# Broadcasting dt*u with one fp32 matmul per group over half the channels, in pairs, with the groups of a step reordered

## Chip, cores and metric

The kernel runs on one NeuronCore of a Trainium2 chip. The metric is the device time of one execution in microseconds (us), lower is better.

## What is computed

Input x has shape (8, 56, 56, 64). Three parts follow one another; the middle one is what the change touches.

```python
x = relu(sum over 32 paths of bottleneck(x) + x)      # 1x1 to 4 channels, 3x3, 1x1 back to 64
t = x as 8 rows of 3136 tokens;  t = t + core(layernorm(t))
t = t + ffn(layernorm(t))                             # 8 experts, the best 2 of each token

def mamba(x):                                         # core: forward, and backward on the flipped row
    xs, z = split(x @ in_proj.T)                      # 128 channels each
    u  = silu(causal_conv4(xs) + conv_b)
    dt = softplus((u @ x_proj.T)[:16] @ dt_proj.T + dt_proj_b)
    h  = scan over tokens: h = exp(dt * A) * h + dt * B * u      # 128 channels x 16 states
    y  = (sum over states of h * C + u * D) * silu(z)
    return y @ out_proj.T
```

## The kernel before, in words

**Steps and groups.** Each of the 8 rows is cut into 7 chunks of 448 tokens (`CH`), and each chunk is scanned in both directions: 14 steps a row, 112 steps in all. The scan has 128 x 16 pairs of channel and state; a step works them off in 16 groups of 128 partitions, a group being 8 channels times 16 states. Group p of a step is n = 16 * step + p; there are 1792 groups.

**One group.** ScalarE makes the decay exp(dt * A) in place in a tile of dt (`dA`, L850, in `dtb`). TensorE spreads dt*u of the 8 channels over the 128 partitions (`pick_du`, L678) into one of three PSUM banks. VectorE multiplies by B (`weigh_b`, L1003) and scans (`scan`, L1013), GpSimd multiplies by C (`by_c`, L1159), and TensorE gathers the states of four groups into y (`gather_y`, L691). `pick_du(n)` waits for scan n-3, whose bank it takes.

**dt and dt*u.** Some slots before a step, GpSimd ends softplus (`soft_dt`, L1180) and multiplies dt by u (`part`, L1188). `part` then cuts off the upper 16 bits twice (L1192), so that three bf16 numbers add up to the fp32 one; the pick of a group is three bf16 matmuls over 128 channels that add up in PSUM. dt itself is written to DRAM by SyncE (`put_dt`, L541) and read back four times, each time 32 channels broadcast to 16 states (`spread_dt`, L548, 896 KB): `dtb[0]` to `dtb[3]`, four groups each. A tile `dtb[j]` is filled once the previous step has scanned the groups in it (wait at L546).

**Order of work.** Every engine runs its own program in order, written out by a loop over slots n. A slot is one group of the scan, and other work is put at slots by tables: `STEP_AT` for a step's own stages, `A_AT` and `F_AT` for the convolution of a later chunk (matmuls L719 and L726, outputs taken by ScalarE at L881 and by VectorE at L1035), `E_AT` for the feed-forward part (L742, L892). A slot below is counted from group 0 of its step. The loops say, slot by slot:

- TensorE: pick of the slot, then the jobs of the bank `MB` (`misc_job`), then the jobs of two rotating banks (`ring_job`; a job waits until the output of the last but one is taken), then gathers, transposes, down projections.
- ScalarE: first the decay of the group six slots ahead (`decays_to(n + AHEAD)`; put off in slots of the feed-forward bursts), then the outputs that it takes for the ring. In steps with odd numbers the third convolution (16 ring jobs of L726 and L881) begins at slot -8 and is spread to slot 5; a burst of the feed-forward part begins at slot 8.
- SyncE: DMAs in the order of the slots, each with its waits.

Convolution and feed-forward work repeat every 32 slots, so two steps make a period.

Of the kernel before, what the change touches and what calls it, by code (L numbers as in the profile page):

```python
# [20 lines left out]
CH = ROWS * WW  # L21
# [7 lines left out]
DI, DS, DR, TAPS = 128, 16, 16, 4  # L29
# [16 lines left out]
RH = 6  # L46
# [12 lines left out]
          "last": [144, 160, 176, 192, 208, 224, 240]}  # L59
LAST = NB * STEPS  # L60
END = NB * G
STEP_AT = {'fetch_xw': -27, 'x': -20, 'silu_u': -20, 'dt': -17, 'soft_in': -17, 'bb': -12, 'copy_bb': -11, 'cc': -10, 'copy_cc': -9, 'z': -5, 'soft_le': -17, 'soft_ym': -17, 'soft_log': -15, 'soft_dt': -14, 'part0': -14, 'part1': -12, 'part2': -3, 'put_dt': -10, 'spread0': -5, 'spread1': -2, 'spread2': -2, 'spread3': 1, 'skip': 8, 'gather0': 9, 'gather1': 13, 'gather2': 15, 'gather3': 19, 'gate': 19, 'out_proj': 21, 'add_out': 21}
UP_AT = (0, 0, 1, 1, 2, 2, 3, 3, 8, 8, 9, 9, 10, 10, 11, 11)
DOWN_AT = (5, 7, 12, 15)
PAIR_AT = (3, 7, 12, 14)
# [5 lines left out]
E_AT = {'mean': 1, 'square': 2, 'var': 2, 'power': 4, 'normed': 4, 'tokens_T': 9, 'logits': 10, 'compare': 12, 'places': 13, 'lead': 13, 'ask': 16, 'weigh': 19, 'share': 19, 'weights': 21, 'weight_parts': 21, 'parts': 25, 'fold': 49, 'out': 53}  # L71
E_LAST = {'mean': 1, 'square': 2, 'var': 2, 'power': 4, 'normed': 4, 'tokens_T': 9, 'logits': 10, 'compare': 12, 'places': 13, 'lead': 13, 'ask': 16, 'weigh': 19, 'share': 19, 'weights': 21, 'weight_parts': 21, 'parts': 25, 'fold': 49, 'out': 53}
EXPERTS = 24
def chunk_of(k):
    k = k % STEPS
    return k // 2 if k % 2 == 0 else NCH - 1 - k // 2
# [6 lines left out]
def build(nc, T):  # L83
    ctx = ExitStack()
    with ctx:
        def sb(name, shape, dt=F32):
            return ctx.enter_context(nc.sbuf_tensor(name, shape, dt))
# [15 lines left out]
        pick = sb("pick", [128, DS, 128], BF16)  # L103
        gather = sb("gather", [128, 56])
        half_pow = sb("half_pow", [128, 82])
        w1 = sb("w1", [C, 128])
# [14 lines left out]
        skip = [sb(f"skip{d}", [DI, 128]) for d in range(2)]  # L121
        decay = [sb(f"decay{d}", [128, DS]) for d in range(2)]
# [17 lines left out]
        u = sb("u", [DI, 2, CH])  # L140
        zy = sb("zy", [DI, 2, CH])
        sp = sb("sp", [128, 3, CH])
        dux = sb("dux", [128, 2, 2, CH])
        duz = sb("duz", [128, 2, CH], BF16)
# [236 lines left out]
        dtb_in = [sem(f"dtb_in{j}") for j in range(4)]  # L381
# [154 lines left out]
        with nc.Block() as block:  # L536
            @block.sync
            def _(sp_):
# [124 lines left out]
            def _(pe):  # L663
# [4 lines left out]
                        pe.wait_ge(s, count)  # L668

                def pick_du(n):  # L670
                    k, i = n // DS, n % DS
# [15 lines left out]
                def gather_y(b):  # L687
                    k, j = b // 4, b % 4
                    pe.wait_ge(hc_ok, 4 * b + 4)
                    for q in range(4):  # L690
                        last = MM(ps[YB][32 * q:32 * q + 32, 0:CH], gather[:, 24 - 8 * j:56 - 8 * j],  # L691
                                  hc[:, (4 * b + q) % 8, :], start=False, stop=(j == 3), skip_group_check=True)
                    last.then_inc(y_acc, 1)

# [120 lines left out]
                    last.then_inc(dn, 1)  # L815

                for n in SLOTS:
                    if 0 <= n < END:
                        pick_du(n)
                    for q in misc_in.get(n, []):  # L820
                        misc_job(q)
                    for q in ring_in.get(n, []):
                        ring_job(q)
                    for kk in steps_at(n, "skip"):
                        skip_y(kk)
                    for j in range(4):
                        for kk in steps_at(n, ("gather0", "gather1", "gather2", "gather3")[j]):
                            gather_y(4 * kk + j)
                    for kk in steps_at(n, "out_proj"):
                        out_proj(kk)  # L830
                    for it, m in now("A", "z_T", n):
                        fold_z(it, m)
                    for it, i in now("E", "down", n):
                        down(it, i)

            @block.scalar
            def _(act):
# [5 lines left out]
                        act.wait_ge(s, count)  # L843

                def dA(n):
                    k, i = n // DS, n % DS
                    if i % 4 == 0:
                        act.wait_ge(dtb_in[i // 4], 16 * (k + 1))
                    a = dtb[i // 4][:, i % 4, :]
                    A.activation(a, a, ACT.Exp, scale=decay[k % 2][:, i:i + 1]).then_inc(a_ok, 1)  # L850

                def decays_to(n):
                    while decays[0] <= min(n, END - 1):
# [53 lines left out]
                def soft_in(kk):  # L907
                    act.wait_ge(m_ps, misc_made("dt", kk))
                    if kk:
                        act.wait_ge(dt_out, 16 * kk)  # L910
                        act.wait_ge(dx_ok, 3 * (kk - 1) + 1)
# [72 lines left out]
            def _(dve):  # L984
# [19 lines left out]

                def scan(n):
                    k, i, d = n // DS, n % DS, (n // DS) % 2
                    bank = ps[BU[n % 3]][:, 0:CH]
# [5 lines left out]
                    V.tensor_tensor_scan(rev(hs[:, n % RH, :], d), rev(dtb[i // 4][:, i % 4, :], d), rev(bank, d),  # L1013
                                         state[:, d, i:i + 1] if k % STEPS >= 2 else zeros[:, :], ALU.mult, ALU.add).then_inc(h_ok, 1)

                def gate(k):
# [122 lines left out]
            def _(pool):  # L1139
# [42 lines left out]
                def part(kk, a):  # L1182
                    x = dux[:, kk % 2]
                    if a == 0:
                        pool.wait_ge(dt_ok, kk + 1)
                        if kk >= 2:
                            pool.wait_ge(bu_ps, DS * (kk - 1))
                        P_.tensor_tensor(x[:, 0, :], sp[:, 1, :], u[:, kk % 2, :], ALU.mult).then_inc(dx_ok, 1)  # L1188
                    else:
                        pool.wait_ge(dx_ok, 3 * kk + a)  # L1190
                        out = x[:, 1, :] if a == 1 else duz[:, kk % 2, :]
                        P_.tensor_tensor(out, x[:, a - 1, :], top(x[:, a - 1, :]), ALU.subtract).then_inc(dx_ok, 1)  # L1192

                def remainder(it, a):
                    if a == 1:
# [66 lines left out]
                for n in SLOTS:  # L1262
# [12 lines left out]
                    for a in range(3):  # L1275
                        for kk in steps_at(n, ("part0", "part1", "part2")[a]):
                            part(kk, a)
# [104 lines left out]
```

## Time and profile before

| what | value |
|---|---|
| three runs | 4772.58, 4791.32, 4798.36 us; median 4791.32 |
| profiled execution: span from its first to its last instruction | 4797.6 us |
| its own time | not marked among the three; the highest of them lies 0.8 us above the span |
| mean granted TensorE clock | 0.962 |
| busy share of the span | TensorE 88%, VectorE 82%, GpSimd 82%, ScalarE 69% |
| scans | 1792 on VectorE at 1.14 us |
| two steps in the middle of the span | 78.8 us |

A busy share is an average; every engine also stands still at waits for the others. Engines: PE is TensorE, PEld its weight load, DVE VectorE, ACT ScalarE, POOL GpSimd, SPq SyncE's queue. The instructions of one line can be counted: the scans stand in the order of the groups, so the scan that starts at 2070.17 us is group 7 of step 46, and the one at 2090.78 us group 15 of that step.

### The profile page before, as it was taken

To read this page: it belongs to the slowest core of one execution; us is meant where nothing else is said; L and a number is where in the kernel's file an instruction comes from. 1 tells how busy PE (TensorE), PEld (TensorE's weight loads), DVE (VectorE), ACT (ScalarE), POOL (GpSimd) and SP (SyncE) were. 2 spreads that over 40 slices of the span, in tenths; PEclk is the share of its full clock that TensorE was granted. 3 is DMA by queue.
4 is the path that set the end of the run, shared out by engine and by line. 5 is a ranking of instruction groups with operands and counts; after the bars stand their busy time and mean duration, and the time that the engine had idled before them with its cause. 6 is when DMAs were issued, how large, how long until landed. Compare 5 with 4: busy or idle time off the path is not lost.

```text
span 4797.6 us, 69755 instructions
## 1 busy us (share of the span) xinstructions
PE 4237.6 (88%) x21206; PEld 1777.2 (37%) x21206; DVE 3946.8 (82%) x5617; ACT 3314.4 (69%) x5382; POOL 3935.2 (82%) x5162
## 2 busy tenths in 40 slices
PE   3677888999999999999989999999999999888887
PEld 1333333333333333333333333333333333333332
DVE  2388888888988888888898989898888888898782
ACT  1455566777777777777767777777777777776675
POOL 1378788889888888898988888889898888898872
PEclk9798999999999999999999999999999999999898
DMA  3457655666656565666666656566656655554430
GB/s 80 107 132 164 150 137 131 141 138 138 143 134 141 138 136 135 140 139 136 141 137 140 146 131 143 132 146 139 141 135 141 140 139 138 134 119 118 98 74 5
DMA packets 255529, 623.06 MB, mean 130 GB/s; under 512 B 105268, under 2 KB 170676, under 8 KB 255028
## 3 DMA queue, kind: packets, MB, share of 16 engines
q1 hardware_dynamic: 255156, 618.60, 56.3%
q8 instruction: 171, 2.80, 0.3%
q14 instruction: 202, 1.65, 0.1%
HBM read 540.85 MB, written 77.65 MB: 129 GB/s over the span
## 4 chain that ended last, share of the span: by engine, by line
PE 37%; POOL 23%; DVE 15%; issue 11%; DMA 8%; ACT 5%; SPq 0%; DVEq 0%; POOLq 0%; ACTq 0%
PE ps L678 9%; POOL hc L1159 8%; PE ps L742 6%; DVE hs L1013 5%; DMA dtb<-dt_scratch 5%; DVE ps L1003 4%; PE ps L691 3%; PE ps L802 3%; PE ps L719 3%; DVE tmpd L1073 2%; ACT hg L892 2%; POOL h L1199 2%; PE ps L813 2%; POOL sp L1172 2%; POOL yw L1259 2%
## 5 line engine op out<-in xcount | busy, mean ns | idle before, releaser
L1159 POOL TENSOR_TENSOR hc<-hs,cb 128x448 f32<-128x448 f32 x1792 | 2026.0, 1137 | 443.9 <-DVE hs L1013 240.7
L1013 DVE TENSOR_TENSOR_SCAN hs<-dtb,state,ps 128x448 f32<-128x448 f32 x1536 | 1754.1, 1142 | 85.6 <-issue 1.1
L1003 DVE TENSOR_TENSOR ps<-ps,bb 128x448 f32<-128x448 f32 x1792 | 1098.4, 613 | 464.3 <-PE ps L678 462.6
L850 ACT ACTIVATE dtb<-dtb,decay 128x448 f32<-128x448 f32 x1792 | 1092.0, 658 | 153.1 <-DMA dtb<-dt_scratch 151.1
L678 PE MATMUL ps<-dux,pick 128*128 128x448 bf16 x3584 | 1036.9, 371 | 114.2 <-DVE hs L1013 102.4
L892 ACT ACTIVATE hg<-ps,be 128x448 f32<-128x448 f32 x896 | 524.1, 631 | 416.5 <-PE ps L742 416.2
L678 PE MATMUL ps<-duz,pick 128*128 128x448 bf16 x1792 | 643.1, 359 | 0.0
L678 PEld LDWEIGHTS ps<-dux,pick 128*128 128x128 bf16 x3584 | 282.7, 100 | 812.9 <-issue 444.1
L742 PE MATMUL ps<-xn,we 64*128 64x448 f32 x1792 | 575.5, 595 | 8.6 <-ACT hg L892 5.4
L881 ACT ACTIVATE rz<-ps,bnb 128x448 f32<-128x448 f32 x448 | 281.4, 628 | 258.5 <-PE ps L726 258.1
L691 PE MATMUL ps<-hc,gather 128*32 128x448 f32 x3584 | 444.7, 565 | 0.0
L813 PE MATMUL ps<-hg,we 128*64 128x448 f32 x1792 | 398.1, 565 | 49.9 <-issue 40.1
L726 PE MATMUL ps<-h,w 96*128 96x448 bf16 x896 | 287.9, 373 | 89.7 <-DVE acc L1035 43.8
L1013 DVE TENSOR_TENSOR_SCAN hs<-dtb,zeros,ps 128x448 f32<-128x448 f32 x256 | 292.2, 1141 | 13.6 <-issue 0.7
L1035 DVE SCALAR_TENSOR_TENSOR acc<-ps,nb,acc 128x448 f32<-128x448 f32 x392 | 265.3, 677 | 38.1 <-PE ps L726 36.0
L802 PE MATMUL ps<-ident,rz 128*112 128x128 f32 x1792 | 285.4, 289 | 8.6 <-DVE res L1047 4.8
L964 ACT ACT_TABLE_LOAD x225 | 288.7, 1283 | 4.0
L742 PEld LDWEIGHTS ps<-xn,we 64*128 64x128 f32 x1792 | 194.7, 187 | 242.5 <-ACT hg L892 115.4
L802 PEld LDWEIGHTS ps<-ident,rz 128*112 128x112 f32 x1792 | 212.1, 140 | 177.5 <-issue 89.3
L678 PEld LDWEIGHTS ps<-duz,pick 128*128 128x128 bf16 x1792 | 175.2, 98 | 191.7 <-issue 16.8
L1259 POOL TENSOR_TENSOR yw<-yw 128x448 f32<-128x448 f32 x168 | 199.0, 1185 | 43.4 <-DVE yw L1093 42.7
L813 PEld LDWEIGHTS ps<-hg,we 128*64 128x64 f32 x1792 | 116.1, 138 | 267.2 <-issue 235.9
(171 smaller groups left out, 6260.3 us busy)
## 6 DMA issues: line engine op xcount, KB each, us to landing
dtb<-dt_scratch SPq DMA_DIRECT2D x448, 896.0 KB, 6.7
slab<-h_scratch SPq DMA_DIRECT2D x168, 290.0 KB, 8.2
dt_scratch<-sp SPq DMA_DIRECT2D x112, 224.0 KB, 1.9
h_scratch<-h2p SPq DMA_DIRECT2D x168, 112.0 KB
h<-h_scratch SPq DMA_DIRECT2D x56, 336.0 KB, 4.3
h_scratch<-h1s SPq DMA_DIRECT2D x56, 232.0 KB, 2.2
xw<-xn_scratch SPq DMA_DIRECT2D x112, 112.8 KB, 2.8
xw<-xn_scratch SPq DMA_DIRECT2D x112, 112.5 KB, 3.9
```

What stands on the lines that cost most here:

```text
L678: last = MM(ps[BU[n % 3]][:, 0:CH], pick[:, i, :], part, start=(a == 0), stop=(a == 2))
L691: last = MM(ps[YB][32 * q:32 * q + 32, 0:CH], gather[:, 24 - 8 * j:56 - 8 * j], hc[:, (4 * b + q) % 8, :], start=False, stop=(j == 3), ski ...
L742: last = MM(out[:, 0:CH], we1[half, m, :], xn2[half, side(it), :], start=True, stop=True)
L802: last = MM(ps[AB][0:TT, j * 128:(j + 1) * 128], src[:, j * TT:(j + 1) * TT], ident[:, :], is_transpose=True, start=(m == 0 and j == 0), s ...
L813: last = MM(ps[AB][C * h:C * h + C, 0:CH], we2[:, ORDER[g], :], hg[:, g % 8, :], start=(g % 4 < 2), stop=(g % 4 >= 2))
L850: A.activation(a, a, ACT.Exp, scale=decay[k % 2][:, i:i + 1]).then_inc(a_ok, 1)
L892: last = A.activation(hg[:, g % 8, :], out[:, 0:CH], ACT.Gelu, bias=be1[:, m:m + 1])
L964: A.preload_act_table_set("natural_log_exp_and_others")
L1003: V.tensor_tensor(bank, bank, bb[:, k % 2, :], ALU.mult).then_inc(bu_ok, 1)
L1013: V.tensor_tensor_scan(rev(hs[:, n % RH, :], d), rev(dtb[i // 4][:, i % 4, :], d), rev(bank, d), state[:, d, i:i + 1] if k % STEPS >= 2 el ...
L1159: P_.tensor_tensor(hc[:, n % 8, :], hs[:, n % RH, :], cb[:, k % 2, :], ALU.mult).then_inc(hc_ok, 1)
L1259: P_.tensor_tensor(yw[:, side(it), :], yw[:, side(it), :], yw[:, 2 + i % 2, :], ALU.add)\
```

## The change

`dux` holds dt*u in fp32 alone, and `pick` is an fp32 tile. A pick is one fp32 matmul over the 64 channels of the half in which its group's 8 channels lie. `group_of` gives the order of the groups in a step: p = 0 to 7 take turns between `dtb[0]` and `dtb[2]`, p = 8 to 15 between `dtb[1]` and `dtb[3]`, so that neighbours come from opposite halves. Both picks of a pair are issued at the even slot. GpSimd's two subtractions are gone. `dtb[0]` and `dtb[2]` may be filled after group 7 of the step before, `dtb[1]` and `dtb[3]` after group 15, and their issues are moved.

```diff
-STEP_AT = {... 'part0': -14, 'part1': -12, 'part2': -3, 'put_dt': -10, 'spread0': -5, 'spread1': -2, 'spread2': -2, 'spread3': 1, ...}
+STEP_AT = {... 'part0': -14, 'put_dt': -10, 'spread0': -6, 'spread1': 1, 'spread2': -5, 'spread3': 2, ...}
+def group_of(p):
+    g, b, q = p // 8, p // 4 % 2, p % 4
+    return g + 2 * ((q + b) % 2), q
 # spread_dt (SyncE)
-    sp_.wait_ge(h_ok, DS * (kk - 1) + 4 * j + 4)
+    sp_.wait_ge(h_ok, DS * (kk - 1) + 8 * (j % 2) + 8)
 # pick_du (TensorE)
-    if i == 0:
-        pe.wait_ge(dx_ok, 3 * (k + 1))
+    half = slice(64 * (j // 2), 64 * (j // 2) + 64)
+    if n % DS == 0:
+        pe.wait_ge(dx_ok, k + 1)
     if n >= 3:
         pe.wait_ge(h_ok, n - 2)
-    for a in range(3):
-        part = duz[:, k % 2, :] if a == 2 else top(dux[:, k % 2, a, :])
-        last = MM(ps[BU[n % 3]][:, 0:CH], pick[:, i, :], part, start=(a == 0), stop=(a == 2))
-    last.then_inc(bu_ps, 1)
+    MM(ps[BU[n % 3]][:, 0:CH], pick[half, 4 * j + q, :], dux[half, k % 2, :], start=True, stop=True).then_inc(bu_ps, 1)
 # the loop over slots of TensorE
-    if 0 <= n < END:
+    if 0 <= n < END and n % 2 == 0:
         pick_du(n)
+        pick_du(n + 1)
 # dA (ScalarE)
-    if i % 4 == 0:
-        act.wait_ge(dtb_in[i // 4], 16 * (k + 1))
+    if n % 8 < 2:
+        act.wait_ge(dtb_in[j], 16 * (k + 1))
 # GpSimd: part(kk, 1) and part(kk, 2), the two subtractions, are left out
```

`gather_y`, `scan` and `dA` take tile and row from `group_of`; what they do is the same.

## Rows read from the trace of the kernel before

**Rows 1.** The page: busy shares, the chain's engines, two DMA issues.
```profile
PE 4237.6 (88%) x21206; PEld 1777.2 (37%) x21206; DVE 3946.8 (82%) x5617; ACT 3314.4 (69%) x5382; POOL 3935.2 (82%) x5162
...
PE 37%; POOL 23%; DVE 15%; issue 11%; DMA 8%; ACT 5%; SPq 0%; DVEq 0%; POOLq 0%; ACTq 0%
...
dtb<-dt_scratch SPq DMA_DIRECT2D x448, 896.0 KB, 6.7
slab<-h_scratch SPq DMA_DIRECT2D x168, 290.0 KB, 8.2
```
**Rows 2.** Stretches: length, busy us of PE, PEld, DVE, ACT, POOL; clock; DMA.
```profile
2029.90:2053.00 23.10, 22.15 (x121) 7.50 (x117) 16.89 (x26) 20.21 (x32) 18.31 (x25) 1.00 0.63 133
...
2071.30:2092.00 20.70, 19.20 (x113) 9.71 (x112) 20.28 (x30) 15.25 (x25) 17.11 (x24) 1.00 0.51 113
```
**Rows 3.** Timeline of ScalarE, steps 46 and 47: start, duration.
```profile
2074.39 0.67 ACT L850 ACTIVATE dtb<-dtb,decay 128x448 f32<-128x448 f32 x1 [2.12 <-DMA dtb<-dt_scratch]
...
2075.39 0.66 ACT L850 ACTIVATE dtb<-dtb,decay 128x448 f32<-128x448 f32 x1
2076.82 0.63 ACT L881 ACTIVATE rz<-ps,bnb 128x448 f32<-128x448 f32 x1 [0.78 <-PE ps L726]
...
2091.87 0.66 ACT L850 ACTIVATE dtb<-dtb,decay 128x448 f32<-128x448 f32 x1
```
**Rows 4.** Timeline of TensorE, steps 45 to 47.
```profile
2040.82 2.46 PE L719 MATMUL ps<-slab,w 96*32 96x448 f32 x24
...
2077.51 0.36 PE L726 MATMUL ps<-h,w 96*128 96x448 bf16 x1
...
2079.23 0.56 PE L678 MATMUL ps<-dux,pick 128*128 128x448 bf16 x2
...
2096.98 0.96 PE L691 MATMUL ps<-hc,gather 128*32 128x448 f32 x8
...
2098.36 0.56 PE L678 MATMUL ps<-dux,pick 128*128 128x448 bf16 x2
```
**Rows 5.** Timeline of VectorE, steps 46 and 47.
```profile
2070.17 1.15 DVE L1013 TENSOR_TENSOR_SCAN hs<-dtb,state,ps 128x448 f32<-128x448 f32 x1
...
2080.47 0.61 DVE L1003 TENSOR_TENSOR ps<-ps,bb 128x448 f32<-128x448 f32 x1
...
2090.78 1.14 DVE L1013 TENSOR_TENSOR_SCAN hs<-dtb,state,ps 128x448 f32<-128x448 f32 x1
...
2099.96 0.61 DVE L1003 TENSOR_TENSOR ps<-ps,bb 128x448 f32<-128x448 f32 x1
```
**Rows 6.** Groups by line: busy us, mean ns of one, idle before.
```profile
L1192 POOL TENSOR_TENSOR duz<-dux 128x448 bf16<-128x448 f32 x112 | 104.5, 933 | 0.0
```
**Rows 7.** Timeline of TensorE, 2104 to 2107 us.
```profile
2104.63 0.56 PE L678 MATMUL ps<-dux,pick 128*128 128x448 bf16 x2
...
2105.89 1.02 PE L742 MATMUL ps<-xn,we 64*128 64x448 f32 x4
2106.84 1.02 PE L684 MATMUL ps<-u,skip 128*128 128x448 f32 x2
```
**Rows 8.** Line 548 alone, two issues close together, 398 us.
```profile
L548 SPq DMA_DIRECT2D dtb<-dt_scratch x2: 548/554/561, 398.3 to 399.6; - x2
...
DMA to landing us min/median/max: 8.8/10.2/11.5
```
**Rows 9.** Timeline of SyncE's queue, steps 45 and 46.
```profile
2025.13 1.40 SPq L592 DMA_DIRECT2D slab<-h_scratch  x3
...
2030.01 0.54 SPq L548 DMA_DIRECT2D dtb<-dt_scratch  x1
...
2071.39 0.55 SPq L548 DMA_DIRECT2D dtb<-dt_scratch  x1
```
**Rows 10.** Stretches of an early step, columns as in the second group.
```profile
609.20:613.50 4.30, 0.00 (x0) 0.00 (x0) 0.80 (x2) 3.47 (x7) 4.30 (x6) 1.00 0.26 65
613.60:620.40 6.80, 5.13 (x16) 3.11 (x17) 6.35 (x9) 3.01 (x7) 6.72 (x8) 0.50 0.71 180
```

More of the change, by code:

```diff
@@ L61 @@
 END = NB * G
-STEP_AT = {'fetch_xw': -27, 'x': -20, 'silu_u': -20, 'dt': -17, 'soft_in': -17, 'bb': -12, 'copy_bb': -11, 'cc': -10, 'copy_cc': -9, 'z': -5, 'soft_le': -17, 'soft_ym': -17, 'soft_log': -15, 'soft_dt': -14, 'part0': -14, 'part1': -12, 'part2': -3, 'put_dt': -10, 'spread0': -5, 'spread1': -2, 'spread2': -2, 'spread3': 1, 'skip': 8, 'gather0': 9, 'gather1': 13, 'gather2': 15, 'gather3': 19, 'gate': 19, 'out_proj': 21, 'add_out': 21}
+STEP_AT = {'fetch_xw': -27, 'x': -20, 'silu_u': -20, 'dt': -17, 'soft_in': -17, 'bb': -12, 'copy_bb': -11, 'cc': -10, 'copy_cc': -9, 'z': -5, 'soft_le': -17, 'soft_ym': -17, 'soft_log': -15, 'soft_dt': -14, 'part0': -14, 'put_dt': -10, 'spread0': -6, 'spread1': 1, 'spread2': -5, 'spread3': 2, 'skip': 8, 'gather0': 9, 'gather1': 13, 'gather2': 15, 'gather3': 19, 'gate': 19, 'out_proj': 21, 'add_out': 21}
 UP_AT = (0, 0, 1, 1, 2, 2, 3, 3, 8, 8, 9, 9, 10, 10, 11, 11)
@@ L102, in build @@
         first = sb("first", [TT, EX, EX])
-        pick = sb("pick", [128, DS, 128], BF16)
+        pick = sb("pick", [128, DS, 128])
         gather = sb("gather", [128, 56])
@@ L142, in build @@
         sp = sb("sp", [128, 3, CH])
-        dux = sb("dux", [128, 2, 2, CH])
-        duz = sb("duz", [128, 2, CH], BF16)
+        dux = sb("dux", [128, 2, CH])
         dtb = [sb(f"dtb{j}", [128, 4, CH]) for j in range(4)]
@@ L670, in pick_du @@
                 def pick_du(n):
-                    k, i = n // DS, n % DS
-                    if i == 0:
-                        pe.wait_ge(dx_ok, 3 * (k + 1))
+                    k, (j, q) = n // DS, group_of(n % DS)
+                    half = slice(64 * (j // 2), 64 * (j // 2) + 64)
+                    if n % DS == 0:
+                        pe.wait_ge(dx_ok, k + 1)
                     if n >= 3:
                         pe.wait_ge(h_ok, n - 2)
-                    for a in range(3):
-                        part = duz[:, k % 2, :] if a == 2 else top(dux[:, k % 2, a, :])
-                        last = MM(ps[BU[n % 3]][:, 0:CH], pick[:, i, :], part, start=(a == 0), stop=(a == 2))
-                    last.then_inc(bu_ps, 1)
+                    MM(ps[BU[n % 3]][:, 0:CH], pick[half, 4 * j + q, :], dux[half, k % 2, :], start=True, stop=True)\
+                        .then_inc(bu_ps, 1)
                 def skip_y(k):
@@ L690, in gather_y @@
                     for q in range(4):
-                        last = MM(ps[YB][32 * q:32 * q + 32, 0:CH], gather[:, 24 - 8 * j:56 - 8 * j],
+                        at = 8 * group_of(4 * j + q)[0]
+                        last = MM(ps[YB][32 * q:32 * q + 32, 0:CH], gather[:, 24 - at:56 - at],
                                   hc[:, (4 * b + q) % 8, :], start=False, stop=(j == 3), skip_group_check=True)
@@ L845, in dA @@
                 def dA(n):
-                    k, i = n // DS, n % DS
-                    if i % 4 == 0:
-                        act.wait_ge(dtb_in[i // 4], 16 * (k + 1))
-                    a = dtb[i // 4][:, i % 4, :]
-                    A.activation(a, a, ACT.Exp, scale=decay[k % 2][:, i:i + 1]).then_inc(a_ok, 1)
+                    k, (j, q) = n // DS, group_of(n % DS)
+                    if n % 8 < 2:
+                        act.wait_ge(dtb_in[j], 16 * (k + 1))
+                    a = dtb[j][:, q, :]
+                    A.activation(a, a, ACT.Exp, scale=decay[k % 2][:, 4 * j + q:4 * j + q + 1]).then_inc(a_ok, 1)
                 def decays_to(n):
@@ L910, in soft_in @@
                         act.wait_ge(dt_out, 16 * kk)
-                        act.wait_ge(dx_ok, 3 * (kk - 1) + 1)
+                        act.wait_ge(dx_ok, kk)
                     A.activation(sp[:, 1, :], ps[MB][:, 0:CH], ACT.Relu, bias=dvec[kk % 2][:, 1:2])
@@ L1006, in scan @@
                     k, i, d = n // DS, n % DS, (n // DS) % 2
+                    j, q = group_of(i)
                     bank = ps[BU[n % 3]][:, 0:CH]
@@ L1012, in scan @@
                     dve.wait_ge(bu_ok, n + 1)
-                    V.tensor_tensor_scan(rev(hs[:, n % RH, :], d), rev(dtb[i // 4][:, i % 4, :], d), rev(bank, d),
+                    V.tensor_tensor_scan(rev(hs[:, n % RH, :], d), rev(dtb[j][:, q, :], d), rev(bank, d),
                                          state[:, d, i:i + 1] if k % STEPS >= 2 else zeros[:, :], ALU.mult, ALU.add).then_inc(h_ok, 1)
@@ L1180, in soft_dt, with step_dt @@
                     P_.tensor_tensor(sp[:, 1, :], sp[:, 2, :], sp[:, 1, :], ALU.add).then_inc(dt_ok, 1)
[L1182 to L1192, printed above, removed]
+                def step_dt(kk):
+                    pool.wait_ge(dt_ok, kk + 1)
+                    if kk >= 2:
+                        pool.wait_ge(bu_ps, DS * (kk - 1))
+                    P_.tensor_tensor(dux[:, kk % 2, :], sp[:, 1, :], u[:, kk % 2, :], ALU.mult).then_inc(dx_ok, 1)
                 def remainder(it, a):
@@ L1274, in _ @@
                         soft_dt(kk)
-                    for a in range(3):
-                        for kk in steps_at(n, ("part0", "part1", "part2")[a]):
-                            part(kk, a)
+                    for kk in steps_at(n, "part0"):
+                        step_dt(kk)
                     for a in (1, 2):
```

## The prediction

> **What bounds the kernel now.** I read the page first. No engine is the bound by itself: the chain that ended last goes through PE, POOL and DVE in turn, and all three are busy for over 80% [rows 1]. Then I cut one period of 78.8 us into stretches: in the first, from group 7 of step 45 on, PE is busy for 22.15 of 23.10 us and DVE for 16.89, so DVE waits for PE; in the third, from group 7 of step 46 on, DVE is busy for 20.28 of 20.70 us and sets the pace itself [rows 2]. Last I read the period engine by engine in the timelines and put each instruction at its slot by counting scans.
>
> The reader is to see in the timelines how close ACT already stands to the landing of `dtb`. ACT's decay of group 0 of step 47 starts after 2.12 us of waiting for that DMA, and only then comes the next decay, and behind it the ring output L881 [rows 3]. PE's next ring job starts at 2077.51, as soon as that output is taken, and pick 12 of step 46 goes out at 2079.23 [rows 4]; DVE takes it at 2080.47 [rows 5]. The pick ends some 0.8 us after its start, so the slack on this path is about 0.5 us. ACT is six slots ahead in groups, yet what stands behind a waiting decay on ACT is on DVE's path within one or two slots.
>
> **What is removed.** POOL loses two subtractions per step, 112 x 2 x 0.933 = 209 us of its busy time (the row of one of them; the other's is the same) [rows 6]; at most one of the two lies on the chain in a period, 0.9 us. TensorE: two bf16 picks, one behind the other, take 1.26 us from the first start to the start of the matmul behind them [rows 7]. The trace has no fp32 pick, but it has its shape: L742 is 64 rows by 128 columns, fp32, in pairs from opposite halves. One pair (four records) lasts 1.02 us, and the next matmul starts 0.95 us after it [rows 7]. So a pair of picks costs 0.95 to 1.02 us instead of 1.26: 0.24 to 0.31 us saved, 4 to 5 us over the 16 pairs of a period if every one were on the path. PE holds 37% of the chain [rows 1]; I take 1.6 us. Together with 0.9 us of POOL I take 2.5 us per period, bounds 0 and 5.
>
> By the page TensorEngine Tiling of the Trainium skill (Key Properties) a change of the tiling mode drains the array, so each pair between full-height matmuls would pay a drain ahead of it and one behind; the row holds the one behind, and with both the saving would fall towards its lower bound of nothing. That page's Theoretical Speedup (twice as fast at 64 rows or fewer) points the other way, to the upper bound.
>
> **What is moved: the landings.** Four transfers per step stay, with the same bytes. What changes is when they may start and when ACT first needs them. Before, groups 0 to 3 need `dtb[0]` alone; after, group 0 needs `dtb[0]` and group 1 `dtb[2]`, and both wait for scan 7 of the step before. Groups 8 and 9 need `dtb[1]` and `dtb[3]`, and both wait for scan 15. One transfer lands 6.7 us after issue [rows 1]. Two issued 1.3 us apart land 8.8 and 11.5 us after their own issues, so the second comes 4.0 us after the first [rows 8]. A pair therefore lands in full 6.7 + 4.0 = 10.7 us after its first issue, and SP issues 0.07 us after the scan (2071.32 to 2071.39) [rows 5, 9]: 10.8 us after the scan.
>
> Group 1's decay is at ACT's slot -5. At that slot before, it ran at 2075.39, which is 4.1 us after scan 7; group 9's decay ran at 2091.87, just as scan 15 ended (2091.92) [rows 3, 5]. Both would now be held until 10.8 us. Behind them on ACT stand outputs of the third convolution, which PE's ring waits for, and behind the ring jobs stand the gathers and the next pair of picks, which DVE waits for.
>
> Stall A, after scan 7 of an even step. Landing 10.8, decay and L881 0.66 + 0.63 [rows 3] make 12.1. From PE's ring job to the start of pick 12 it is 2079.23 - 2077.51 = 1.7 [rows 4], the pair 1.0 [rows 7], a hand-over 0.1: 14.9 us. Before, DVE takes pick 12 at 2080.47, 9.15 us after scan 7 [rows 5]. Stall A = 14.9 - 9.15 = 5.7 us.
>
> Stall B, after scan 15. Again 12.1 to the taken output. Then L713 (64 rows, fp32: 0.95 as the pair), one L726 (0.36), gather and transposes up to the pick, 2098.36 - 2096.98 = 1.4 [rows 4, 7], the pair 1.0 and 0.1: 15.9 us. Before, DVE takes pick 4 at 2099.96, 8.0 us after scan 15 [rows 5]. Stall B = 7.9 us. For the even steps' groups 0, 1, 8 and 9 the bursts put ACT's decays off by several slots, so I take no hold there.
>
> Stall C, on SP and the DMA engines. The slab of the second convolution (three DMAs of 290 KB [rows 1]) was issued at 2025.13, ahead of the wait for scan 7 of step 45, which let go at 2030.01 [rows 9]. Its slot (-3) is now behind both spreads and so behind that wait. Its bytes come after 1.8 MB of `dtb`: 10.8 us, and 870/896 x 4.0 = 3.9 more, 14.7 us after scan 7. PE's second convolution started at 2040.82 [rows 4], 10.9 us after it. Stall C = 3.8 us, on the stretch where DVE waits for PE [rows 2], so it adds in full. Its lower bound is nothing, if the packets of the slab share the engines evenly.
>
> **The pick's own wait.** A pair at slot n waits for scan n-2 where the single pick waited for n-3, so PE's gathers and ring jobs of that slot are held up to one scan longer. DVE still has a weighing and a scan to do, some 1.75 us [rows 5], against 1.0 us for the pair. I take nothing, bound 1 us per period. The wait of pick 0 for the last subtraction goes.
>
> **The sum.** Per period 5.7 + 7.9 + 3.8 - 2.5 = 14.9 us. From step 11 to step 101 the pattern is the same in all 46 odd steps: 46 x 14.9 = 685 us. The ten steps before these have other tables; I add 30 for what is held there, bounds 0 and 60. The profiled span of 4797.6 becomes 5513; the median of the runs stands 6 us below the span, so 5507 us.
>
> **What the clock may add.** Behind a stretch of 4.3 us without a matmul PE was granted 0.50 of its clock for 6.8 us, 1.2 in place of 2.4 GHz [rows 10]. Stalls A to C leave PE idle for several us each. The paths behind them hold 2 to 3 us of PE time that would double. I leave it out of the sum and put up to 4 us per period into the upper bound. By the Trainium skill's page TensorE: Matmul & The Clock Gate (Why this matters for your kernels) idle gaps between bursts bring the clock back to half, which would happen in every stall; that is rival 4.
>
> **The rivals.**
> 1. The waits are absorbed and the savings remain: faster. ACT is busy 69% [rows 1] and the decay of group 0 of step 47 starts 17 us ahead of the end of the scan before its own [rows 3, 5], which speaks for it. It decides if a pair lands within 10.8 - 5.7 = 5.1 us of scan 7 and 10.8 - 7.9 = 2.9 us of scan 15; 6.7 us for a single transfer speaks against it. Price: 2.5 to 5 us less in 56 periods, 4510 to 4660 us. A twofold rate, as the Trainium skill's TensorEngine Tiling (Theoretical Speedup) has it, would lie here too.
> 2. Only one of A and B reaches DVE, since PE or DVE is late there for another reason: 46 x (7.9 - 2.5) = 250 us, about 5040.
> 3. Picks of a pair do not overlap, as each has a wait of its own: 2 x 0.95 us in place of 1.26, 0.64 us more per pair, up to 10 us per period on top: some 5700 to 5950. L742 in 1.02 us speaks against it where both banks are free.
> 4. The clock falls in each stall: 46 x 4 = 184 us more, about 5690.
>
> **How the numbers follow.** The forecast and the clock together 0.80 (0.70 and 0.10), rival 2 0.07, rival 3 0.04, rival 1 0.09, of which 0.02 within 0.5%. Half a percent, 24 us, is about what a measurement of this kernel can tell from no change. Low end of the range: A and B 0.8 us smaller each, no C, gains of 5: 46 x 7.0 = 322, about 5110. High end: no extra first steps, gains of 0.5 and clock and pick wait 4 us: 46 x 20.9 = 960, about 5750. Faster 0.07, same 0.02, slower 0.91.
>
> **What would show it.** In the trace after: ACT's waits for the landing of `dtb` come to some 46 x (6 + 9) = 700 us; spreads come in pairs, 0 and 2 right after scan 7, 1 and 3 right after scan 15, and the second lands some 10.7 us after the first issue; the odd steps' decays of groups 1 and 9 start there; DVE's idle time ended by picks grows by several hundred us; L1192 is gone, PE's picks are 64 rows, two in about 1 us; a period is 92 to 95 us. The prediction is wrong if periods shrink, if DVE does not wait behind held decays, or if pairs land in well under 10 us.

## The result, and the profile after

The change makes the kernel slower: 6043.83 us median of four runs (6035.94 to 6067.57) against 4790.75 us of four runs of the kernel before, a ratio of 1.263, 95% interval 1.2594 to 1.2665. The forecast was 5507 us, 5110 to 5750: the direction was right, the size was not. The profiled execution has a span of 6046.7 us, 1249 us more than before.

First the page of the kernel after: busy shares, the granted clock in 40 slices, the chain's engines, two DMA issues.

```profile
PE 4677.2 (77%) x19414; PEld 1817.2 (30%) x19414; DVE 3876.4 (64%) x5617; ACT 3297.5 (55%) x5382; POOL 3756.9 (62%) x4938
...
PEclk9677788888888888888888888888888888888898
...
PE 42%; DMA 29%; DVE 9%; ACT 8%; issue 7%; SPq 3%; POOL 1%; DVEq 0%; ACTq 0%; POOLq 0%
...
dtb<-dt_scratch SPq DMA_DIRECT2D x448, 896.0 KB, 9.0
slab<-h_scratch SPq DMA_DIRECT2D x168, 290.0 KB, 11.7
```

Compare with [rows 1]. PE has fewer matmuls and more busy time, POOL is busy for 178 us less, and DMA has gone from 8% to 29% of the chain. The same bytes take 9.0 us to land instead of 6.7. The waits of the whole span say which engine waits for what (engine, line, releaser: us in total, times, longest):

```profile
DVE ps L1010 <- PE ps L683: 1379.7, 436, 48.7
ACT dtb L857 <- DMA dtb<-dt_scratch: 1108.7, 237, 11.6
...
PE ps L725 <- DMA slab<-h_scratch: 142.0, 49, 10.5
```

ACT's decays wait 1109 us for dt; before it was 151. DVE waits 1380 us for picks; before it was 463.

One period (102.7 us in place of 78.8), cut at its stalls, shows where they lie; the columns are those of [rows 2]:

```profile
2631.05:2640.50 9.45, 5.66 (x31) 3.19 (x31) 5.66 (x8) 1.73 (x3) 8.08 (x11) 0.85 0.87 197
2640.50:2648.00 7.50, 5.77 (x14) 1.90 (x12) 3.50 (x5) 3.65 (x5) 2.39 (x3) 0.50 0.09 14
...
2658.50:2666.00 7.50, 3.01 (x14) 1.20 (x11) 3.95 (x7) 1.10 (x2) 7.33 (x8) 0.93 0.85 198
2666.00:2676.20 10.20, 6.63 (x21) 2.06 (x22) 4.06 (x7) 3.65 (x7) 4.69 (x6) 0.55 0.47 126
...
2685.00:2700.00 15.00, 10.21 (x41) 3.47 (x41) 12.15 (x18) 11.50 (x19) 9.54 (x13) 0.97 0.83 183
2700.00:2709.10 9.10, 8.43 (x45) 2.44 (x45) 0.00 (x0) 4.75 (x9) 2.44 (x4) 0.67 0.05 13
```

The rows come in pairs. In the first of each the DMA engines are 83 to 87% busy: dt lands, and behind it the slab in the last pair. In the first two of these ACT works for 1.73 of 9.45 and 1.10 of 7.50 us. In the second the DMA engines are idle or half idle, the granted clock is 0.50, 0.55, 0.67, and DVE is busy for less than half of the time, or not at all: PE works off what was held, mostly at half clock.

Now engine by engine. SP, where DVE's scan 7 of step 46 ends at 2631.05, its scan 15 at 2658.50 and scan 7 of step 47 at 2684.97:

```profile
2631.12 1.20 SPq L554 DMA_DIRECT2D dtb<-dt_scratch  x2
...
2658.58 1.16 SPq L554 DMA_DIRECT2D dtb<-dt_scratch  x2
...
2685.04 1.19 SPq L554 DMA_DIRECT2D dtb<-dt_scratch  x2
2686.32 1.52 SPq L598 DMA_DIRECT2D slab<-h_scratch  x3
```

ACT, which answers to [rows 3]:

```profile
2637.40 0.67 ACT L857 ACTIVATE dtb<-dtb,decay 128x448 f32<-128x448 f32 x1 [4.25 <-DMA dtb<-dt_scratch]
2637.98 0.52 ACT L945 ACTIVATE xn<-ps 128x448 f32<-128x448 f32 x1
2641.55 0.67 ACT L857 ACTIVATE dtb<-dtb,decay 128x448 f32<-128x448 f32 x1 [3.05 <-DMA dtb<-dt_scratch]
2642.13 0.61 ACT L888 ACTIVATE rz<-ps,bnb 128x448 f32<-128x448 f32 x1
...
2668.88 0.67 ACT L857 ACTIVATE dtb<-dtb,decay 128x448 f32<-128x448 f32 x1 [2.93 <-DMA dtb<-dt_scratch]
```

PE, which answers to [rows 4, 7]:

```profile
2634.63 1.02 PE L683 MATMUL ps<-dux,pick 64*128 64x448 f32 x4
2638.55 1.66 PE L787 MATMUL ps<-wr,xn 64*112 64x8 f32 x8 [2.90 <-ACT xn L945]
...
2642.80 0.56 PE L732 MATMUL ps<-h,w 96*128 96x448 bf16 x1 [1.73 <-ACT rz L888]
2643.28 1.86 PE L742 MATMUL ps<-xw,wz 64*128 64x448 f32 x2
2645.07 1.10 PE L808 MATMUL ps<-ident,rz 128*112 128x128 f32 x4
2646.10 1.87 PE L683 MATMUL ps<-dux,pick 64*128 64x448 f32 x4
...
2670.12 1.86 PE L719 MATMUL ps<-xT,w 64*128 64x448 f32 x2 [3.57 <-ACT rz L888]
...
2700.67 4.71 PE L725 MATMUL ps<-slab,w 96*32 96x448 f32 x24 [3.82 <-DMA slab<-h_scratch]
```

DVE, which answers to [rows 5]: the picks at which the three stalls end.

```profile
2648.00 0.63 DVE L1010 TENSOR_TENSOR ps<-ps,bb 128x448 f32<-128x448 f32 x1 [3.35 <-PE ps L683]
...
2676.20 0.63 DVE L1010 TENSOR_TENSOR ps<-ps,bb 128x448 f32<-128x448 f32 x1 [5.51 <-PE ps L683]
...
2709.12 0.63 DVE L1010 TENSOR_TENSOR ps<-ps,bb 128x448 f32<-128x448 f32 x1 [10.23 <-PE ps L683]
```

The reader is to follow the first stall through these. The two transfers are issued 0.07 us after scan 7. The first lets group 0's decay go at 2637.40, the second group 1's only at 2641.55, 10.5 us after the scan. ACT takes the ring output L888 behind it, PE's next ring job L732 starts, and a pair of picks that lasts 1.02 us at 2634.63 lasts 1.87 us at 2646.10. DVE gets pick 12 at 2648.00.

### The profile page after: what moved, and what is told of

Read it like the earlier page. It is cut to its first block, busy times and chain, and to the rows that moved or that the text cites. A ratio compares the mean times of both kernels' runs of the same rounds, so it can differ in the third digit from the quotient of the medians.

```text
span 6046.7 us, 65947 instructions
## 1 busy us (share of the span) xinstructions
PE 4677.2 (77%) x19414; PEld 1817.2 (30%) x19414; DVE 3876.4 (64%) x5617; ACT 3297.5 (55%) x5382; POOL 3756.9 (62%) x4938
## 4 chain that ended last, share of the span: by engine, by line
PE 42%; DMA 29%; DVE 9%; ACT 8%; issue 7%; SPq 3%; POOL 1%; DVEq 0%; ACTq 0%; POOLq 0%
DMA dtb<-dt_scratch 19%; DMA slab<-h_scratch 10%; PE ps L683 9%; DVE hs L1021 5%; PE ps L819 5%; PE ps L748 5%; PE ps L697 4%; PE ps L725 4%; PE ps L808 2%; ACT hg L899 2%; DVE ps L1010 2%; ACT dtb L857 2%; PE ps L742 2%; SPq L554 2%; PE ps L774 2%
## 5 line engine op out<-in xcount | busy, mean ns | idle before, releaser
L683 PE MATMUL ps<-dux,pick 64*128 64x448 f32 x3584 | 1241.8, 652 | 51.3 <-DVE hs L1021 51.2
L732 PE MATMUL ps<-h,w 96*128 96x448 bf16 x896 | 326.9, 422 | 447.0 <-ACT rz L888 241.4
L683 PEld LDWEIGHTS ps<-dux,pick 64*128 64x128 f32 x3584 | 373.0, 204 | 591.5 <-DVE hs L1021 347.9
L697 PE MATMUL ps<-hc,gather 128*32 128x448 f32 x3584 | 506.2, 636 | 0.0
L888 ACT ACTIVATE rz<-ps,bnb 128x448 f32<-128x448 f32 x448 | 278.9, 623 | 148.5 <-PE ps L732 148.3
L748 PEld LDWEIGHTS ps<-xn,we 64*128 64x128 f32 x1792 | 236.3, 188 | 375.1 <-ACT hg L899 297.3
L725 PE MATMUL ps<-slab,w 96*32 96x448 f32 x1344 | 231.1, 846 | 143.5 <-DMA slab<-h_scratch 142.0
L808 PE MATMUL ps<-ident,rz 128*112 128x128 f32 x1792 | 324.5, 317 | 4.2 <-ACT rz L888 3.2
L732 PEld LDWEIGHTS ps<-h,w 96*128 96x128 bf16 x896 | 78.8, 104 | 775.8 <-ACT rz L888 331.0
L787 PE MATMUL ps<-wr,xn 64*112 64x8 f32 x448 | 86.4, 319 | 203.5 <-ACT xn L945 203.5
L911 ACT ACTIVATE u<-ps,dvec 128x448 f32<-128x448 f32 x112 | 70.9, 633 | 292.2 <-PE ps L775 292.2
## 6 DMA issues: line engine op xcount, KB each, us to landing
slab<-h_scratch SPq DMA_DIRECT2D x168, 290.0 KB, 11.7
```

What stands on the lines that cost most here:

```text
L683: MM(ps[BU[n % 3]][:, 0:CH], pick[half, 4 * j + q, :], dux[half, k % 2, :], start=True, stop=True)\
L697: last = MM(ps[YB][32 * q:32 * q + 32, 0:CH], gather[:, 24 - at:56 - at], hc[:, (4 * b + q) % 8, :], start=False, stop=(j == 3), skip_grou ...
L725: last = MM(out[32 * a:32 * a + 32, 0:CH], w2[:, dy * QUADS + a, :], area.rearrange("p (r w) -> p r w", w=PW)[:, :, 0:WW], start=(dy == 0) ...
L732: last = MM(out[:, 0:CH], w3[:, j // 2, 2 * (j % 2):2 * (j % 2) + 2, :].rearrange("p a b -> p (a b)"), h3[:, j // 2, :], start=True, stop= ...
L748: last = MM(out[:, 0:CH], we1[half, m, :], xn2[half, side(it), :], start=True, stop=True)
L808: last = MM(ps[AB][0:TT, j * 128:(j + 1) * 128], src[:, j * TT:(j + 1) * TT], ident[:, :], is_transpose=True, start=(m == 0 and j == 0), s ...
```

## The experiments

Fifteen kernels. The period is the mean over steps 12 to 99, from scan to scan: 79.94 us before, 103.79 after. Each kernel is given with its ratio to the kernel before.

**Order alone.** The kernel before, with the order of groups, waits and issues of the change; picks in three bf16 parts and GpSimd's subtractions stay.

```diff
-'spread0': -5, 'spread1': -2, 'spread2': -2, 'spread3': 1
+'spread0': -6, 'spread1': 1, 'spread2': -5, 'spread3': 2
-sp_.wait_ge(h_ok, DS * (kk - 1) + 4 * j + 4)
+sp_.wait_ge(h_ok, DS * (kk - 1) + 8 * (j % 2) + 8)
+    (group_of in dA, pick_du, scan and gather_y as in the change)
```

> The kernel before with the new order of groups, its waits and the new slots of the spreads, and with the three bf16 picks and GpSimd's split left as they were. If the landings of the dt pairs hold ScalarE and the clock falls behind each hold, the periods are as long as in the changed kernel: 5900 to 6150 us. If the fp32 picks or their pairing are the cost, it runs like the kernel before, about 4800 us.

Measured: 6055.97 us, 1.265 (1.2611 to 1.2688), period 103.70 us. The order and the landings that it needs bring the whole loss by themselves; the new picks, their pairing and GpSimd's part together make no measurable difference beside them (103.70 against 103.79 us).

**fp32 picks alone.** The order, waits and issues of before; one fp32 matmul over 64 channels per pick, each at its own slot, GpSimd without the split.

```diff
 # the changed kernel, with group_of and the issues of before
-    g, b, q = p // 8, p // 4 % 2, p % 4
-    return g + 2 * ((q + b) % 2), q
+    return p // 4, p % 4
-        if 0 <= n < END and n % 2 == 0:
-            pick_du(n)
-            pick_du(n + 1)
+        if 0 <= n < END:
+            pick_du(n)
```

> The changed kernel's fp32 pick over 64 channels, without the split, but the groups in the old order, the spreads at their old slots and one pick per slot (neighbours come from the same half and can't overlap). If the landings are the cause, no decay is held: 4750 to 5050 us, the upper part if single fp32 picks of 0.95 us are on the path. If the fp32 pick is the cause, near 6000 us.

Measured: 4866.36 us, 1.0163 (1.0134 to 1.0193), period 80.31. The fp32 pick is not the cause of the loss.

**No decay ahead of its landing.** The changed kernel, but ACT makes the decays of groups 0 to 7 no earlier than one slot before their step, and of 8 to 15 no earlier than slot 6, instead of six slots ahead.

```diff
 # decays_to
+    k, r = divmod(n - AHEAD, DS)
+    n = min(n, DS * k + (7 if r < 6 else 15 if r < 15 else n))
     while decays[0] <= min(n, END - 1):
```

> The changed kernel, but ScalarE issues the decays of groups 0 to 7 not before slot -1 and those of groups 8 to 15 not before slot 6, so that nothing stands behind a decay whose tile has not landed. If the held decays are the cause, stalls A and B go, 17.5 us of each period of 103 us, and stall C (the late slab, some 5 to 8 us a period) stays: 5050 to 5300 us. If the cost lies in the picks or in the DMA traffic itself, it stays above 5800 us.

Measured: 5103.2 us, 1.0655 (1.062 to 1.0691), period 85.82. ACT's waits for dt fall from 1109 to 70 us over the span, and 18.0 us per period are gone: stalls A and B.

**The slab earlier.** The changed kernel, and then the one just shown, with the stage `cut` and so the slab's DMAs four slots earlier, ahead of the spreads on SP.

```diff
-A_AT = {'cut': -11, ...
+A_AT = {'cut': -15, ...
```

> The changed kernel with the slab of the second convolution issued four slots earlier, ahead of the spreads and their wait. Stall C alone goes. The changed kernel takes 7.7 us longer than the one before on that path in a period, 4.8 of it the late slab and 2 to 3 PE's half clock behind it: 46 x 5 to 7.7, so 5690 to 5810 us. If the slab's share is nothing or its time is only waited elsewhere, 5950 us or more.

> As the one before, and the slab of the second convolution is issued four slots earlier, ahead of the spreads and their wait. If A, B and C are the whole loss, what is left is the kernel before plus the savings of the picks: 4600 to 4850 us. If the slab is not held by the spreads, no better than the run before.

Measured: 5815.82 us, 1.2147 (1.2123 to 1.2171), period 98.77; and with both edits 4878.68 us, 1.02 (1.016 to 1.024), period 80.64. The slab is worth 5.0 us per period with the held decays and 5.2 without them, so the stalls add: 18.0 + 5.2 of the 23.85 us. Two edits, one in ACT's loop and one in a table for SP, take back all but 0.7 us per period, with the changed order and its pairs in place. The times stand 6 and 29 us above what was expected of them: no saving by the picks shows.

**The clock.** The changed kernel, with useless bf16 matmuls of 64 columns ahead of five places where PE waits in the stalls. In the first kernel each has a start flag and disturbs the y that is being summed in the same bank, so its output is not y; in the second they add without one, in two to three times the number.

```diff
+def warm(c):
+    for _ in range(c):
+        MM(ps[YB][:, CH:512], identb[:, :], identb[:, 0:64], start=True, stop=True, ...)
 # ahead of the waits of logits, third convolution (jobs 5, 12), paths_in, second convolution
+WARM = {'logits': 25, 5: 14, 12: 38, 'paths_in': 32, 'second': 34}      # warm
+WARM = {'logits': 105, 5: 36, 12: 112, 'paths_in': 72, 'second': 80}    # warm_long, start=False, stop=False
```

> The changed kernel with small matmuls of no use (64 columns, into spare columns of the bank of y) ahead of the five places in a period where TensorE stands still: 25 ahead of the router's matmul, 14 and 38 ahead of two third convolutions, 32 ahead of the first and 34 ahead of the second convolution. Nothing else is changed, and the waits stay. If the fall of TensorE's clock behind the holds is 6 us of a period, 5700 to 5850 us. If the clock costs nothing, or the small matmuls don't keep it up, 6000 us or more.

> The kernel of the run warm with two to three times as many useless matmuls ahead of the five waits (logits 105, third convolution 36 and 112, paths_in 72, second convolution 80, at some 0.035 us each), since in warm the holds went on for 0.9 to 3.4 us after the last of them. They now add into the spare columns without a start flag. Theory (the half clock behind the holds is worth some 6 us per period): below full clock falls under 8 us per period, and the time is 5680 to 5850. Rival (the clock costs little, as what it slows lies under other waits): below full clock falls as far, and the time stays over 5950. If the matmuls are longer than a hold, they lengthen it, which shows as PE busy at that line when the awaited output comes.

Measured: 6004.79 us, 1.2545 (1.2518 to 1.2571), and 5936.03 us, 1.24 (1.2364 to 1.2436). Time below full clock falls from 31.6 to 24.4 and 12.7 us per period, the period to 102.70 and 101.21. PE of the second kernel, in stall A and at the slab of one period:

```profile
2561.05 0.95 PE L799 MATMUL ps<-wr,xn 64*112 64x8 f32 x8 [1.51 <-ACT xn L957]
...
2562.32 1.28 PE L679 MATMUL ps<-identb 128*128 128x64 bf16 x36
2564.93 0.55 PE L742 MATMUL ps<-h,w 96*128 96x448 bf16 x1 [1.33 <-ACT rz L900]
2565.41 1.86 PE L752 MATMUL ps<-xw,wz 64*128 64x448 f32 x2
...
2622.48 2.50 PE L679 MATMUL ps<-identb 128*128 128x64 bf16 x80
2626.20 2.46 PE L735 MATMUL ps<-slab,w 96*32 96x448 f32 x24 [1.22 <-DMA slab<-h_scratch]
```

The second convolution takes 2.46 us in place of 4.71, and the interval at which stall C ends (slots 29 to 30 of the period) falls from 11.16 to 9.28 us: 1.9 us for the clock. In this stall A the useless matmuls ended 1.5 and 1.3 us before the awaited outputs, and L752 behind them takes 1.86 us as before: the clock fell.

In other periods of the same run it did not. Take the stretch from the start of the held decay (of group 1 in A, of group 9 in B) to the pick that ends the stall. The rows, with the columns of [rows 2], are A and B of the period before the one just shown, then A of that one:

```profile
2465.55:2469.68 4.13, 4.13 (x50) 2.32 (x48) 3.50 (x5) 3.63 (x5) 1.23 (x2) 1.00 0.16 41
2491.27:2496.28 5.01, 3.77 (x20) 1.36 (x20) 1.48 (x3) 3.65 (x7) 3.79 (x5) 1.00 0.41 124
2563.68:2570.13 6.45, 5.20 (x12) 1.90 (x12) 2.34 (x5) 3.65 (x5) 2.39 (x3) 0.50 0.00 0
```

A takes 4.13 us at full clock and 6.45 at half, and 2648.00 - 2641.55 = 6.45 in the period of the changed kernel shown above. B, with the same jobs behind the decay, takes 5.01 us at full clock, against 2676.20 - 2668.88 = 7.32 there. So in these periods the clock is worth 2.3 us in either stall; from the scan to the pick, A and B with the clock kept take 15.0 and 16.1 us. The clock stayed full over this stretch in 6 of the 44 periods in A and in 9 in B, which is why the means fell so little and neither theory's numbers came.

**The pairs, in the changed order.** Each pick at its own slot (the loop as in the run of fp32 picks alone).

> The changed kernel with each pick issued at its own slot instead of in pairs. If pairs overlap and their earlier wait costs nothing, this is slower by some of the 0.9 us that two picks then take more: 6050 to 6250 us. If waiting for scan n-2 already at the even slot is a cost of the change, it is faster: 5900 to 6000 us.

Measured: 6335.59 us, 1.3242 (1.3212 to 1.3272), period 108.92. Issued in pairs the picks save 5.1 us per period here, more than was expected.

**Pairs without the new landings.** Each dt tile holds 16 channels of either half, so the groups stay in the order of the tiles, with the waits and issues of before, and neighbours still come from opposite halves.

```diff
-    g, b, q = p // 8, p // 4 % 2, p % 4
-    return g + 2 * ((q + b) % 2), q
+    return p // 4, (0, 2, 1, 3)[p % 4]
 # spread_dt: two transfers of 448 KB in place of one
+    for h in range(2):
+        src = dt_dram[kk % 2, 64 * h + 16 * j:64 * h + 16 * j + 16, :]...
+        sp_.dma_start(dtb[j][:, 2 * h:2 * h + 2, :]..., src...)
 # tables of picks, decays, weights: channels in that order
```

> The fp32 picks in pairs from opposite halves, but each dt tile holds 16 channels of either half, so that four groups in a row need one tile and the spreads keep the old slots and waits (each in two DMAs of half the size). If the landings were the loss and pairs save about 0.3 us against two bf16 picks, it is as fast as the kernel before or faster: 4650 to 4800 us, below the 4866 us of single fp32 picks. If pairs cost more than they save, 4870 us or more.

Measured: 4871.83 us, 1.0184 (1.0121 to 1.0247), period 81.42. With the holds gone the time is within 2.5% of the kernel before, but it is above it, as the rival had it.

**Some pairs split.** In that kernel, and in the one with decays and slab moved, the picks of slots 6, 7, 12, 13, 28, 29 of the 32 go out one by one.

```diff
+ALONE = (6, 7, 12, 13, 28, 29)
-        if 0 <= n < END and n % 2 == 0:
+        if 0 <= n < END and n % 32 in ALONE:
+            pick_du(n)
+        elif 0 <= n < END and n % 2 == 0:
```

> The kernel of the run halves (both halves in every dt tile, no held decays), but the picks of the slots 6, 7, 12, 13 and 28, 29 of the 32 go out alone, each at its own slot, and the other 26 in pairs as before. In halves the intervals before slots 6, 12 and 28 were longer than in the kernel before by 0.7, 0.6 and 1.4 us and those of fp32_only were not. Theory (a pair goes late where a burst stands ahead of the even slot): period 81.4 becomes about 79, time 4700 to 4800, level with or under the kernel before. Rival (what a pair gains is lost at the next slot whatever its place): 4840 to 4890, as halves and fp32_only.

> The kernel of the run cap_cut (the order of the change, decays never hoisted past a landing, slab fetched four slots earlier), with the same three pairs split into single picks. Theory as for halves_mix: period 80.6 becomes about 78.3, time 4740 to 4820 (its first steps are 20 us longer). Rival: 4850 to 4900, as cap_cut.

Measured: 5077.53 us, 1.0609 (1.0574 to 1.0644), and 5091.46 us, 1.0627 (1.0595 to 1.0658). Theory and rival missed in both: some 5 us per period are lost. PE of the first, from slot 9 on:

```profile
2179.78 0.55 PE L734 MATMUL ps<-h,w 96*128 96x448 bf16 x2
2180.87 0.36 PE L734 MATMUL ps<-h,w 96*128 96x448 bf16 x1 [0.54 <-ACT rz L892]
2181.78 1.02 PE L744 MATMUL ps<-xw,wz 64*128 64x448 f32 x2 [0.54 <-DVE acc L1047]
2182.72 0.65 PE L810 MATMUL ps<-ident,rz 128*112 128x128 f32 x4
2183.30 1.77 PE L685 MATMUL ps<-dux,pick 64*128 64x448 f32 x2
2185.01 1.86 PE L776 MATMUL ps<-xw,wx 128*128 128x448 f32 x2
```

Behind two idle times of 0.54 us the clock falls to half (granted 1.00 from 2178.0 to 2181.8, 0.50 from 2183.4 to 2190.0), and the single pick there takes 1.77 us. Why the split leads to this was not taken further.

**Each pair twice.** The same pairs, each matmul issued two times.

```diff
-            pick_du(n)
-            pick_du(n + 1)
+            for again in range(2):
+                pick_du(n, again)        # counts up bu_ps only the second time
+                pick_du(n + 1, again)
```

> The kernel of the run halves with every pair of picks issued twice, so TensorE works about 0.95 us more per pair, 15 us per period of two steps, and a pick is handed over that much later. The result is the same. Theory (what a pair saves turns into short idle times, behind which the clock falls; in halves 6.7 us per period are below full clock, in fp32_only, with 14 us more of matmuls per period, 0.1): below full clock falls under 3 us per period and the time is 4800 to 4880, not above that of halves. Rival (TensorE's time in the picks is on the path, and the clock matters little): up to 0.95 us more at each slot where DVE waits for a pick, some six per period, 4.872 + 46 x 5.7 us, some 5050 to 5150.

Measured: 5294.88 us, 1.1065 (1.1041 to 1.1089), period 89.43; below full clock 3.1 us per period in place of 6.7. The clock was better and the time 8.0 us per period worse. That is beyond the rival's 5050 to 5150, and it says what the rival said: PE's time in the picks is on the path, at about half its price (8.0 of 15.2 us).

**What pairs are worth, taken apart.** Then why does the kernel of halves not gain against single picks? Three more kernels: halves with each pick at its own slot; that one with the order half 0, 0, 1, 1 in a tile (`return p // 4, p % 4`), so that only every second neighbour changes the half; and the run of fp32 picks alone with both picks of a pair at the even slot, from one half.

> The kernel of the run halves with every pick at its own slot, so neighbours still come from opposite halves but none is issued beside another. Theory (pairs are worth some 5 us per period here too, as between single and the changed kernel, and the alternation or the half-size transfers cost 5 to 6 us against fp32_only): period 85 to 88, 5050 to 5200. Rival (pairs gain nothing once there are no holds): 4840 to 4900, as fp32_only.

> The kernel of halves_single with the four groups of a tile in the order half 0, half 0, half 1, half 1; transfers and all else stay. If the alternation of halves from pick to pick is what costs, it falls to the level of fp32_only, 4850 to 4920; if the half-size transfers cost, it stays within 1% of halves_single.

> The kernel of the run fp32_only with both picks of a pair issued at the even slot; they come from one half there, so they do not overlap. It measures the earlier wait and the later hand-over of a pair alone. Theory (the second pick's wait for scan n-2 holds TensorE's jobs of that slot): 2 to 4 us per period more than fp32_only, 4960 to 5060. Rival (the wait costs nothing): 4850 to 4890.

| picks | neighbours from | median us | ratio, 95% interval | period us |
|---|---|---|---|---|
| single (fp32_only) | one half | 4866.36 | 1.0163, 1.0134 to 1.0193 | 80.31 |
| single, half-size transfers (halves_seq) | one half, two by two | 4889.98 | 1.0208, 1.0184 to 1.0231 | 80.79 |
| single, half-size transfers (halves_single) | alternating | 5060.73 | 1.0581, 1.0529 to 1.0633 | 84.22 |
| pairs, half-size transfers (halves) | alternating | 4871.83 | 1.0184, 1.0121 to 1.0247 | 81.42 |
| pairs (fp32_pairs) | one half | 5323.61 | 1.1108, 1.1068 to 1.1149 | 89.69 |

A pair that overlaps gains 189 us over single picks in the same order; the order that it needs costs 171 us against picks that stay in one half two by two; and issuing two picks at the even slot costs 457 us where they do not overlap. Gain and price cancel. Where the alternation loses can be seen at PE's slot 10. Single picks in the order 0, 0, 1, 1:

```profile
2142.11 0.64 PE L684 MATMUL ps<-dux,pick 64*128 64x448 f32 x1
2142.12 0.65 PE L788 MATMUL ps<-wr,xn 64*112 64x8 f32 x5
2142.59 0.54 PE L684 MATMUL ps<-dux,pick 64*128 64x448 f32 x1
2142.63 0.44 PE L788 MATMUL ps<-wr,xn 64*112 64x8 f32 x3
```

and alternating:

```profile
2219.36 1.02 PE L684 MATMUL ps<-dux,pick 64*128 64x448 f32 x2
2220.22 0.86 PE L788 MATMUL ps<-wr,xn 64*112 64x8 f32 x8
```

In the first the pick and the 64-row logits job run side by side, 0.96 us for both; in the second, with the pick from the other half, one behind the other, 1.72 us from the first start to the last end. So here the single pick already had a partner, the logits job. That it lost it hangs on which half the pick of slot 10 lies in; an order that alternates and puts it in the other half was not run. Of the 3.4 us per period between the two kernels, 1.6 lie at slots 10 to 13 and 1.5 at slots 27 to 30, and of the 5.7 us below full clock in the second kernel (0.0 in the first) 4.8 lie there too; no run separates clock and lost overlap.

None of these kernels beats the one before.

## Why the prediction was right and wrong

**Right: the landings.** ACT's decays of groups 1 and 9 of the odd steps start 10.3 to 11.7 us after scans 7 and 15 in all of steps 11 to 107, forecast 10.8 (ACT's waits for dt came to 1109 us, not some 700: 18.5 us in each of the 44 periods, not 15, and 296 us at the ends of the span); SP issues the pairs where it was said; the pair of picks lasts 1.02 us, as L742 did [rows 7]. All three stalls are there, each ended by a pick. Rival 1 (absorbed) and rival 2 (one stall only) fell with the run of the order alone and with the rows of DVE above. Rival 3 fell too: the pairs overlap. For the odd steps' stalls the decision to add them was right: taking away the holds and then the slab's delay gave 18.0 and 5.2 us.

**Wrong: the size.** Per period the forecast was 14.9 us and 23.85 came. The period shown, against [rows 3 to 5]:

| term | forecast | measured |
|---|---|---|
| stall A, scan 7 to pick 12 | 14.9 - 9.15 = 5.7 | 16.95 - 9.15 = 7.8 |
| stall B, scan 15 to pick 4 | 15.9 - 8.0 = 7.9 | 17.7 - 8.0 = 9.7 |
| stall C, scan 7 of an odd step to the second convolution (forecast), to pick 14 (measured) | 14.7 - 10.9 = 3.8 | 24.15 - 16.48 = 7.7 |
| savings (forecast), the rest of the period (measured) | -2.5 | -1.3 |
| sum | 14.9 | 102.7 - 78.8 = 23.9 |

The step that failed is "I leave it out of the sum": the clock. In A, from the ring job to DVE's pick, PE needs 2648.00 - 2642.80 = 5.2 us, and the forecast had 1.7 + 1.0 + 0.1 = 2.8; the decay came even a little early. In B it is 2676.20 - 2670.12 = 6.1 us against 3.8. In C the slab let PE go 15.7 us after the scan, 1.0 later than forecast, and the rest is the second convolution at 4.71 in place of 2.46 us and the gather behind it at 1.36 in place of 0.96. Together the rows at half clock account for about 2.4 + 2.3 + 2.6 us, some 7 of the 9 us that were missing; the upper bound had 4 for clock and pick wait together. The run with useless matmuls bears this out: 2.3 us in A and 2.3 in B where the clock was kept, 1.9 in the mean at C. With the clock kept A and B took 15.0 and 16.1 us from the scan to the pick, where the sum had 14.9 and 15.9. So rival 4 was right that the clock falls in each stall, and its 4 us per period were little more than half of the price.

The page TensorE: Matmul & The Clock Gate of the Trainium skill (Why this matters for your kernels) says that idle gaps between bursts bring the clock back to half; the trace agrees, with 0.50 to 0.67 behind each of the three holds. The prediction gave this 0.10 where [rows 10] already showed the half clock behind a gap of 4.3 us, shorter than stalls A and B as it forecast them (5.7 and 7.9 us).

**The savings** were sized by the pair against two bf16 picks, 0.95 to 1.02 against 1.26 us. In the period shown the rest, outside the three stalls, is 1.3 us shorter; no run says how much of that is the picks. With the holds taken away nothing came: two picks that stay in one half and are issued one by one cost more matmul time than the bf16 ones and yet only 1.6%, and the pairs of halves are no better. The lower bound, nothing, was the right value. "I take nothing" for the pick's own wait can't be separated from the pair in the changed kernel; where a pair does not overlap, issuing both at the even slot costs 9.4 us per period (fp32_pairs against fp32_only), far beyond the bound of 1 us. Two ends of rivals were added up a little off, and nothing hangs on them: 4791 - 56 x 2.5 is 4651, not 4660, for rival 1, and 5507 + 46 x 10 is 5967, not 5950, for rival 3.

**The ends of the span.** Steps 0 to 11 took 162 us more, not 30: the steps there, odd and even, hold decays just as the later odd ones do (groups 1 and 9 start 10.4 to 16.0 us after the scans in steps 1 to 11, before -0.5 to 10.7), so the reading that their other tables nearly spare them was wrong. From step 100 on it is 38 us, forecast with the odd steps up to 101 alone. Sum: 44 x 23.85 + 162 + 38 = 1249 us.

**What stays open.** How the loss by alternation divides between lost overlap and clock, and why splitting six pairs costs 5 us per period. Two sets of dt tiles, which would take the waits for scans 7 and 15 away, were not tried.

## What to carry to other kernels

When the order of use inside a step changes, ask first what each buffer's release and landing become: here two groups that follow one another now need two transfers that start together, and the engine that makes the decays was told to run six slots ahead, so it stood at the landing with everything else queued behind it. A stall that leaves TensorE idle is to be priced with the work behind it at half clock from the start, whenever the trace shows such a fall behind a gap of that length. And before paying for partners that share the array, look in the trace whether a half-height matmul already overlaps with its neighbours: there the gain may be spent already.

## What was not expected of the hardware

- Half-height matmuls of quite different lines ran side by side (a pick and a logits job: 0.96 us for both, 1.72 us where they come from the same half).
- Two idle times of TensorE of 0.54 us, with one matmul of 0.36 us between them, stood ahead of a fall to half clock (halves_mix); idle times of 0.54 and 0.44 us at the same place of the kernel of halves did not, in the period looked at.
- In the second kernel with useless matmuls, stall B kept its clock in one period where idle times of 1.63 and 1.79 us were left, and stall A lost it in the next where 1.51 and 1.33 us were left, with some 2.5 us of matmuls between the two in either. The length of the idle time alone does not tell the two apart.
